# Vision tower on one core: the dense pixel buffer in pairs of patches, copied by two engines in six half pieces each

## The edit

`xd` becomes [partition, 128 pairs of patches, step, 2]: the two patches of a pair lie side by side for each step, and a pair's steps follow one another. A matmul reads its step as 128 pairs, each pair 42 elements after the one before. The copies go by thirds of the steps (7 steps, those of one channel's tail) and by halves of the patches (128 of 256). VectorE and ScalarE each copy six such pieces for each group, for group 0 too; each piece reads seven neighbouring columns of a patch and writes them two elements apart. The pieces have new slots: the first third in slots 4 and 5 of the round before, the second in slot 7 of the round before and slot 0, the last in slots 2 and 3 of the group's own round. A pixel buffer's reload waits for all twelve pieces.

```diff
-    T_AT = [4, 6]
     T_DONE = [4, 6, 8]
+    PIECES = 2
+    X_AT = {0: ((0, 1, 1),), 2: ((0, 2, 0),), 3: ((0, 2, 1),), 4: ((1, 0, 0),), 5: ((1, 0, 1),), 7: ((1, 1, 0),)}
-        xd = sb("xd", [T128, STEPS, GI * NPP])
+        xd = sb("xd", [T128, GI * NPP // 2, STEPS, 2])
 ... load_pixels, on the DMA queue of SyncE
-                eng.wait_ge(s_xm0, 8)
-                upto(eng, s_xm, 8, g - 3)
-                upto(eng, s_xq, C, g - 2)
+                upto(eng, s_xm, C * PIECES, g - 2)
+                upto(eng, s_xq, C * PIECES, g - 2)
 ... patch_products, on TensorE
-                    if s == s0:
-                        if g == 0:
-                            pe.wait_ge(s_xm0, slot + 1)
-                        upto(pe, s_xm, 8, g - 1, slot + 1)
                     if s == s0 or s % TAIL == 0:
-                        upto(pe, s_xq, C, g, s // TAIL + 1)
-                    mm = nc.tensor.matmul(ps_t[:, 0:GI * NPP], w_tok[0:KP, s, :], xd[0:KP, s, :],
+                        upto(pe, s_xm, C * PIECES, g, (s // TAIL + 1) * PIECES)
+                        upto(pe, s_xq, C * PIECES, g, (s // TAIL + 1) * PIECES)
+                    mm = nc.tensor.matmul(ps_t[:, 0:GI * NPP], w_tok[0:KP, s, :], xd[0:KP, :, s, :],
 ... ScalarE
-            def pixel_tail(g, c):
-                if c == 0:
+            def pixel_columns(g, c, k):
+                if c == 0 and k == 0:
                     act.wait_ge(s_x[g % 2], (g // 2 + 1) * 16 * C * GI)
-                upto(act, s_pt, 8, g - 1, T_DONE[c])
-                px = xbuf[g % 2].rearrange("p (a n) -> p n a", n=PS)
-                copy(xd[96:96 + PS, c * TAIL:(c + 1) * TAIL, :], px[32 * c:32 * c + PS, STEPS:PS, :], s_xq)
+                if k == 0:
+                    upto(act, s_pt, 8, g - 1, T_DONE[c])
+                px = xbuf[g % 2].rearrange("p (a r n) -> p a r n", r=2, n=PS)
+                dense = xd[:, :, :, :].rearrange("p a s r -> p a r s")
+                n = GI * NPP // 4
+                a0, s0 = k % 2 * n, c * TAIL
+                copy(dense[96:96 + PS, a0:a0 + n, :, s0:s0 + TAIL],
+                     px[32 * c:32 * c + PS, a0:a0 + n, :, STEPS:PS], s_xq)
-            pixel_tail(0, 0)
-            for k in range(4):
-                pixel_columns(0, k)
-            pixel_tail(0, 1)
-            for k in range(4, 8):
-                pixel_columns(0, k)
+            for k in range(PIECES):
+                pixel_columns(0, 0, k)
+            pixel_columns(0, 1, 0)
 ...
-                    if slot == 0 and T:
-                        pixel_tail(i, 2)
-                    if slot in T_AT and on(i, -1):
-                        pixel_tail(i + 1, T_AT.index(slot))
+                    for ahead, c, k in X_AT.get(slot, ()):
+                        if on(i, -ahead):
+                            pixel_columns(i + ahead, c, k)
 ... VectorE: the same loop over X_AT, three pieces of group 0 ahead of body(0, 0, 0), and
-                s0, n = sum(T_SLOT[:k]), T_SLOT[k]
-                upto(dve, s_pt, 8, g - 1, k + 1)
-                px = xbuf[g % 2].rearrange("p (a n) -> p n a", n=PS)
-                v.tensor_copy(xd[0:96, s0:s0 + n, :], px[0:96, s0:s0 + n, :]).then_inc(s_xm, 1)
+                px = xbuf[g % 2].rearrange("p (a r n) -> p a r n", r=2, n=PS)
+                dense = xd[:, :, :, :].rearrange("p a s r -> p a r s")
+                n = GI * NPP // 4
+                a0, s0 = k % 2 * n, c * TAIL
+                v.tensor_copy(dense[0:96, a0:a0 + n, :, s0:s0 + TAIL], px[0:96, a0:a0 + n, :, s0:s0 + TAIL]).then_inc(s_xm, 1)
```

More of the change, by code:

```diff
@@ L203, in vit_tower_kernel @@
         s_gapz = sem("blocks_zeroed")
+        s_xq = sem("pixel_tail_dense")
         s_xm = sem("pixel_columns_dense")
-        s_xm0 = sem("first_pixel_columns_dense")
-        s_xq = sem("pixel_tail_dense")
         s_pt = sem("patch_products_by_slot")
@@ L735, in _ @@
             bodies(sp, body)
-            upto(sp, s_xm, 8, G - 2)
-            upto(sp, s_xq, C, G - 1)
+            upto(sp, s_xm, C * PIECES, G - 1)
+            upto(sp, s_xq, C * PIECES, G - 1)
             sp.dma_start(w1_sb[:, :, 0:HID], w1.rearrange("e c n -> c e n")).then_inc(s_moew, 16)
@@ L1178, in _ @@
             act.preload_act_table(ACT.Exp)
-            def pixel_columns(g, k):
-                s0, n = sum(T_SLOT[:k]), T_SLOT[k]
-                px = xbuf[g % 2].rearrange("p (a n) -> p n a", n=PS)
-                copy(xd[0:96, s0:s0 + n, :], px[0:96, s0:s0 + n, :], s_xm0)
-            def pixel_tail(g, c):
-                if c == 0:
-                    act.wait_ge(s_x[g % 2], (g // 2 + 1) * 16 * C * GI)
-                upto(act, s_pt, 8, g - 1, T_DONE[c])
-                px = xbuf[g % 2].rearrange("p (a n) -> p n a", n=PS)
-                copy(xd[96:96 + PS, c * TAIL:(c + 1) * TAIL, :], px[32 * c:32 * c + PS, STEPS:PS, :], s_xq)
+            def pixel_columns(g, c, k):
+                if c == 0 and k == 0:
+                    act.wait_ge(s_x[g % 2], (g // 2 + 1) * 16 * C * GI)
+                if k == 0:
[6 more added lines that the diff above has]
+                     px[32 * c:32 * c + PS, a0:a0 + n, :, STEPS:PS], s_xq)
             def copy(dst, src, s):
                 nc.scalar.activation(dst, src, ACT.Copy).then_inc(s, 1)
-            pixel_tail(0, 0)
-            for k in range(4):
-                pixel_columns(0, k)
-            pixel_tail(0, 1)
-            for k in range(4, 8):
-                pixel_columns(0, k)
+            for k in range(PIECES):
+                pixel_columns(0, 0, k)
+            pixel_columns(0, 1, 0)
             def body(i, j, p):
@@ L1569, in body, with pixel_columns @@
                                             bg_bc[:, :].unsqueeze(1).broadcast_to([S, GI, E]), ALU.add).then_inc(s_gt, 1)
[L1570 to L1575, removed]
-                if k == 0:
-                    dve.wait_ge(s_x[g % 2], (g // 2 + 1) * 16 * C * GI)
-                s0, n = sum(T_SLOT[:k]), T_SLOT[k]
-                upto(dve, s_pt, 8, g - 1, k + 1)
-                px = xbuf[g % 2].rearrange("p (a n) -> p n a", n=PS)
-                v.tensor_copy(xd[0:96, s0:s0 + n, :], px[0:96, s0:s0 + n, :]).then_inc(s_xm, 1)
+                    for ahead, c, k in X_AT.get(slot, ()):
+                        if on(i, -ahead):
+                            pixel_columns(i + ahead, c, k)
+            def pixel_columns(g, c, k):
+                if c == 0 and k == 0:
+                    dve.wait_ge(s_x[g % 2], (g // 2 + 1) * 16 * C * GI)
+                if k == 0:
+                    upto(dve, s_pt, 8, g - 1, T_DONE[c])
+                px = xbuf[g % 2].rearrange("p (a r n) -> p a r n", r=2, n=PS)
[3 more added lines that the diff above has]
+                v.tensor_copy(dense[0:96, a0:a0 + n, :, s0:s0 + TAIL], px[0:96, a0:a0 + n, :, s0:s0 + TAIL]).then_inc(s_xm, 1)
             def weight_sums(g1, r):
```

## What the kernel has to compute

```python
def tok(X, W, b, class_token, pos_embed):          # X [64, 3, 224, 224], W [128, 2352]
    patches = X.reshape(B, C, 8, 28, 8, 28)
    patches = patches.transpose(0, 2, 4, 1, 3, 5).reshape(B, 64, 2352)   # 64 patches of 3 x 28 x 28
    tokens = jnp.einsum('bpi,hi->bph', patches, W) + b
    tokens = jnp.concatenate([cls, tokens], axis=1)                      # 65 tokens of 128
    return tokens * pos_embed[None, :, :]

h = tok(x, ...)
h = h + slice_attention(layernorm(h), ...)          # 8 heads, 32 slices
h = h + block(layernorm(h), ...)                    # self-attention, then a mixture of 8 experts, top 1
```

## Baseline

| what | value |
|---|---|
| time, median of 3 runs | 1091.77 us (1088.0 to 1094.27) |
| profiled execution, its own time | 1087.78 us |
| its span in the trace | 1085.6 us |
| busy over the span: TensorE / VectorE / ScalarE / GpSimd | 926.6 / 730.7 / 568.1 / 394.1 us |
| busy from 300 to 400 us: TensorE / VectorE / ScalarE / GpSimd | 92.65 / 77.46 / 56.87 / 35.80 us |
| granted TensorE clock from 300 to 400 us, share of full | 0.91 |
| `xd` copies: VectorE x120 / ScalarE x56 | 143.3 / 178.2 us |
| patch-product matmuls x672 | 210.2 us |
| chain that ended last: TensorE / VectorE / ScalarE | 47% / 22% / 2% |

### One profiled run, no edit

One profiled execution on the slowest core, in us unless ns is written; L12 is line 12 of the kernel. 1 busy time (PEld: TensorE's weight loads), 2 busy tenths in 40 slices (PEclk: granted clock), 3 DMA queues, 4 the chain that ended last, 5 costly groups with the idle time before them and its releaser, 6 DMA issues.

```text
span 1085.6 us, 19938 instructions
## 1 busy us (share of the span) xinstructions
PE 926.6 (85%) x6474; PEld 800.8 (74%) x6475; DVE 730.7 (67%) x2358; ACT 568.1 (52%) x1019; POOL 394.1 (36%) x495
## 2 busy tenths in 40 slices
PE   2678988999898989899999989898999888659881
PEld 1567877878787878778787878787797777558771
DVE  7286585685969696878787787859655565446662
ACT  1856466464746565655646464644424232148770
POOL 6010011222324242332424242524323344539995
PEclk9788869888988989898989898989858665569996
DMA  7784422404040312313040400000000050024334
GB/s 174 188 176 90 90 56 44 90 6 90 6 90 21 80 45 56 70 40 84 19 90 11 90 11 1 12 1 12 9 3 11 1 186 6 8 55 54 52 47 98
DMA packets 75761, 61.65 MB, mean 57 GB/s; under 512 B 8120, under 2 KB 72348, under 8 KB 75484
## 3 DMA queue, kind: packets, MB, share of 16 engines
q1 hardware_dynamic: 64684, 54.58, 21.5%
q0 software_dynamic: 7808, 4.83, 3.4%
q10 hardware_dynamic: 3184, 1.14, 0.6%
HBM read 51.45 MB, written 11.75 MB: 58 GB/s over the span
## 4 chain that ended last, share of the span: by engine, by line
PE 47%; DVE 22%; issue 12%; POOL 8%; SPq 5%; DMA 2%; ACT 2%; POOLq 0%; DVEq 0%; ACTq 0%
PE ps_t L902 7%; PE ps_a L946 5%; DVE xd L1582 4%; PE ps_s L913 4%; PE ps_e L933 4%; PE ps_a L963 4%; POOL rs_m L532 3%; PE ps_a L1060 3%; PE ps_a L977 3%; PE ps_a L1042 2%; PE ps_e L922 2%; DVE bd L1533 2%; SPq L474 2%; PE ps_a L1016 2%; PE ps_f L970 2%
## 5 line engine op out<-in xcount | busy, mean ns | idle before, releaser
L902 PE MATMUL ps_t<-xd,w_tok 124*128 124x256 f32 x672 | 210.2, 436 | 16.3 <-ACT xd L1194 16.3
L1194 ACT ACTIVATE xd<-arena 28x1792 f32<-28x1792 f32 (+2 forms) x56 | 178.2, 3193 | 13.1 <-DMA arena<-in_x 12.3
L1582 DVE COPY xd<-arena 96x512 f32<-96x512 f32 (+1 forms) x120 | 143.3, 1200 | 28.6 <-DMA arena<-in_x 25.1
L902 PEld LDWEIGHTS ps_t<-xd,w_tok 124*128 124x128 f32 x672 | 133.8, 216 | 37.2 <-issue 11.2
L1194 ACT ACTIVATE eT<-ps_e 65x260 f32<-65x260 f32 x128 | 49.1, 383 | 212.5 <-PE ps_e L922 211.0
L1539 DVE RECIPROCAL rcx<-ps_e 65x4 f32<-65x4 f32 x128 | 22.4, 175 | 155.1 <-PE ps_e L933 154.3
L810 POOL TENSOR_TENSOR km<-kT,head_mask 128x260 f32<-128x260 f32 x128 | 81.3, 641 | 124.8 <-PE ps_s L913 124.7
L913 PE MATMUL ps_s<-km,qT 128*65 128x260 f32 x256 | 97.7, 469 | 12.5 <-DVE e L1432 10.3
L922 PEld LDWEIGHTS ps_e<-ident,e 65*65 65x65 f32 x512 | 60.3, 173 | 60.0 <-issue 52.9
L933 PE MATMUL ps_e<-va,eT 65*65 65x17 f32 x1024 | 94.5, 228 | 10.1 <-ACT eT L1194 9.9
L933 PEld LDWEIGHTS ps_e<-va,eT 65*65 65x65 f32 x1024 | 87.5, 165 | 18.4 <-ACT eT L1194 14.6
(11 more groups left out here) (244 smaller groups left out, 2003.2 us busy)
## 6 DMA issues: line engine op xcount, KB each, us to landing
arena<-in_x SPq DMA_DIRECT2D x192, 196.0 KB
osb<-rows_by_expert SPq DMA_DIRECT2D x40, 66.0 KB, 1.9
h_rows<-h SPq DMA_DIRECT2D x16, 130.0 KB
out<-h_rows SPq DMA_DIRECT2D x1, 2080.0 KB, 8.8
arena<-in_L_ffn_W SPq DMA_DIRECT2D x1, 2048.0 KB, 9.7
arena<-in_L_tok_W SPq DMA_DIRECT2D x1, 1176.0 KB, 6.0
h_rows<-hT_all SPq DMA_DIRECT2D x2, 512.0 KB
rows_by_expert<-ts,pos_i POOLq DMA_INDIRECT x64, 2.2
```

The lines of the kernel that those rows point to most:

```text
L902: mm = nc.tensor.matmul(ps_t[:, 0:GI * NPP], w_tok[0:KP, s, :], xd[0:KP, s, :], start=(s == 0), stop=(s == STEPS - 1))
L1194: nc.scalar.activation(dst, src, ACT.Copy).then_inc(s, 1)
L1582: v.tensor_copy(xd[0:96, s0:s0 + n, :], px[0:96, s0:s0 + n, :]).then_inc(s_xm, 1)
```

## Forecast, written ahead of the run

Between 300 and 700 us neither TensorE nor VectorE alone was taken to set the pace; waits alternate. From 1091.8 us, 26 us over some 13 full groups and 3 us at the start, 29 together, gave 1063 us, range 1036 to 1093.

## Timing with the edit

Change in run time: -6.8%.

The changed kernel takes 1019.87 us (median of 4 runs, 1010.91 to 1030.83) against 1090.74 us before (4 runs): a ratio of 0.9321, 95% interval 0.9248 to 0.9394. That is 71 us less, where 29 us less had been forecast. The longest run after, 1030.83 us, is a slow one and stands outside the ratio; by the ratio the gain is 74 us.

What follows compares the result with a forecast made beforehand.

Steps and rivals of the forecast that it cites:

- The copies get cheaper, and the sum goes by VectorE's: Pixel copies, slots 4 to 7: four long VectorE copies (6.2 us) become three pieces (3.0 us), up to 3.2 us per group.
- A piece costs 1.0 us on either engine: Pixel copies: 896 elements take 1.0 us; per group VectorE spends 6.0 instead of 9.6 us, ScalarE 6.0 instead of 10.5.
- TensorE's idle time of 3.4 us a round caps the gain, so 2.0 us a round: Full groups: TensorE idles 7.3%, about 3.4 of 47 us, capping the gain; 2.0 us over some 13 groups, 26 us.
- ScalarE has no term of its own: ScalarE's pixel copies: costed at 6.0 instead of 10.5 us per group, while the per-group gain was taken from VectorE's stretch.
- Three us at the start, from sharing group 0: Kernel start: ScalarE alone made group 0 dense before the change; 3 us counted as gained there.
- The matmul's reads of pairs might double its time: Patch matmul: pairs 42 elements apart might double its 428 ns, adding 288 us, some 1350 us; called unlikely, slower overall 0.18.
- The later reload of the pixel buffers has time to land: Pixel load: starts some three slots later but has most of a round left to land; no time counted.

## Afterwards

### Why the prediction was wrong in size: two copies and a clock in one round

The main cause of the gain of 71 us is the copying time of both engines together. With the old layout and slots, but both engines copying half of the patches (VectorE's copies at 4.8 instead of 9.6 us a round, ScalarE's tails, its part of the columns, at 1.84 instead of 3.49 us each), the kernel took 1028.65 us against 1091.23: 62.6 of the 71 us. VectorE's half alone gave 33 us, ScalarE's alone 5 to 9; the two do more together than their sum. A round here is one group of four images further in the pipeline.

The total of that kernel agrees better than its parts. Where the clock stayed at 0.95 to 0.98 its full rounds took 45.1 to 45.4 us, as short as those of the change. But other rounds fell to 0.79 and took 53.7, so that its last nine rounds gained 22 us where those of the change gained 43; it made up for that in its first six. So the copying time accounts for the short rounds, and what else the change does to keep the clock up in all of them is not shown.

Point by point:

- *The copies get cheaper, and the sum goes by VectorE's.* Right as far as it went. With VectorE's pieces slowed from 0.76 to 1.21 us each in the changed kernel, 28 us were lost; with ScalarE's slowed from 1.12 to 1.87 us, 10 us. But VectorE's cheaper copies alone are not the gain: halved in the old kernel they gave 33 us.
- *A piece costs 1.0 us on either engine.* Too dear for VectorE (0.76 us in the middle of the kernel, 0.64 the usual one), close for ScalarE (1.12). VectorE spends 4.6 us a round, not 6.0, against 9.6 before. The price was laid to reads 28 elements apart, about 2 ns an element; VectorE's copies of 512 elements, with the same reads, had taken 621 ns, 1.2 an element, in the rows that it drew on.
- *TensorE's idle time of 3.4 us a round caps the gain, so 2.0 us a round.* This is the step that failed. A full round fell by some 5 us, from 51.2 to between 45.6 and 46.5, more than the cap itself. TensorE's idle time gave 1.6 us of it; the larger part, 3.5 us, came out of its busy time, 47.6 us a round before and 44.1 after. The cap took TensorE's 92.7% as work that cannot shrink. But 10.2 of the 51.2 us a round were spent at 1.2 GHz, and there its busy time is long because its clock is low: 54 matmul records in 10.2 us, 98 in the next 10.1 us at 2.4 GHz. The granted clock of 0.91 stood in the table ahead of the prediction and was put into no term. With extra matmuls in TensorE's waits, and the copies as dear as before, rounds at full clock took 48.6 us and those at 0.93 took 51.4; with ScalarE's copying halved, 48.1 at full clock and 51.1 at 0.90. By these rounds the half-speed stretch was worth some 2.6 to 3.0 us a round in kernels with the old copies. The change took most of it away: from 300 to 650 us its granted clock is 0.97, against 0.90 before. Half-speed time of 10.2 us a round before and some 2.8 after is, by an estimate from these clocks, 3.7 us of busy time less at the same work, near the 3.5 measured.
- *What the copies give directly.* From 48.6 us at full clock, in the kernel with nine more matmuls a round, or 48.1 with ScalarE's copying halved, to 45.7 at full clock after the change: an estimate of 2.4 to 2.9 us a round, more than the 2.0 that had been counted for the whole.
- *ScalarE has no term of its own.* It was costed (10.5 to 6.0 us a round) and then left out of the sum, which followed VectorE's part of the chain of waits; ScalarE held 2% of the whole chain. That was so only as long as VectorE held the round. With VectorE's copying halved, TensorE waited 3.6 us a round for copies of the exponentials that stood behind a tail of 3.46 us; with both halved, 0.2 us. The length of one piece seems to count more than the sum: in the changed kernel six pieces of 1.87 us, 11.2 us a round, cost only 10 us in all. Their slots differ too, so length and place were not told apart.
- *Three us at the start, from sharing group 0.* It was 2.9 us at the first group's tokens (54.8 to 51.9 us), though by another way: VectorE stood 11.0 us behind a load of constants before its first pixel copy, and the first patch product began at 38.9 us instead of 28.1. The gain came from running without breaks after that: ScalarE alone had copied group 0 in 21.2 us; now it copies its six pieces in 6.3 us and VectorE its six in 3.3. That the sum comes out at the 3 us forecast, with an 11.0 us wait that nobody counted, is luck.
- *The matmul's reads of pairs might double its time.* They did not: the median record of the patch product takes 403 instead of 379 ns, 6% more, and the product's sum stays at 210 us.
- *The later reload of the pixel buffers has time to land.* It had: from 300 to 650 us neither VectorE nor TensorE waits for a load.

The new layout, slots and halves were not shown to gain anything by themselves. With both engines' copies fully dear in them (VectorE's dearer than before, 11.1 against 9.6 us a round) the time scattered from 1077.71 to 1117.74 us, against 1088.35 for the kernel before, measured beside it. The 9 us between 1028.65 and 1019.87 us may be theirs, or that of the half-speed stretches that some rounds of the kernel with both halves kept, or nothing, since the intervals of the two ratios overlap (0.9354 to 0.9461 and 0.9248 to 0.9394); this stays open. What holds the clock up was not isolated either: in the old kernel, at a mean clock of 0.831, eleven small matmuls a round left it at 0.832, nine large ones took it to 0.870.

### What to carry to other kernels

A busy share of TensorE is no cap on a gain as long as the granted clock of that stretch is below 1: split a round's time into waits, half-speed time and work at full clock before saying what a faster neighbour can give. Look past the first releaser, too: an engine that is off the chain can become the next wait as soon as the first shrinks, as ScalarE did here with 3.6 us a round, and there look at the length of its longest single piece beside its sum. Where a run says that one part alone gives half, run both parts together before giving the rest to something else, and compare the rounds as well as the total.

### What the runs showed of the hardware

VectorE's copy time went by the shape of the walk, from 0.71 to 2.07 ns per element for the same fp32 copy between buffers: 896 elements in 0.636 us with reads of seven neighbours and writes two elements apart; 1.11 us with reads 28 elements apart and writes in pairs; 1.86 us with both jumping; and before the change 512 elements (two steps) in 0.62 us but 768 (three steps) in 1.55 us, though both read 28 elements apart and write without a gap. The Trainium skill, "VectorE: DVE Perf Modes", section "Mode 2×_2P — use both read ports for one tensor", says that a copy within SBUF can stream two halves of its pattern at once if the outermost dimension is even, or odd and the same on both sides. Two steps against three agrees with that, if the three steps of the gapless side count as one run of 768. A run agrees: when only half of the patches were copied, the three steps no longer touched, and 384 elements took 0.62 us on average (0.52 to 0.75), less than half of the 1.55 us of 768. The section does not account for the walk that jumps on both sides, seven steps outermost, at 1.86 us.

One of VectorE's six pieces a round takes 1.35 us instead of 0.64. It is the one that starts 0.2 us into GpSimd's product of 65 x 512 (timeline of after: start us, us, what):

```profile
392.05 1.04 POOL L865 TENSOR_TENSOR w<-w,mx 65x512 f32<-65x512 f32 x1 [3.37 <-DVE mx L1583]
...
392.25 1.35 DVE L1575 COPY xd<-arena 96x896 f32<-96x896 f32 x1
```

It ends at 393.60 us, 0.51 us after GpSimd's instruction, near a usual piece's length. The Trainium skill, "SBUF — State Buffer", section "Who interferes with whom", says that VectorE in a two-port mode shares a port pair with GpSimd, and that whoever issues first holds it for the whole instruction. The trace agrees; the long three-step copies of before (1.48 to 1.60 us) showed no such step.

The cheap copies seem to hold up GpSimd in turn. Two other pieces a round run beside a short instruction of GpSimd on 65 x 4 elements and keep their usual 0.64 us; GpSimd's takes some 1.58 us beside one of them and 1.32 beside the other, where it took 1.01 to 1.04 beside the long copies of before. The mean of the first of the two from 300 to 650 us, before and after (half of those counted run beside a copy, and durations on GpSimd are rough):

```profile
L802 POOL TENSOR_TENSOR rs_f<-ve_f,mhalf 65x4 f32<-65x4 f32 x14 | 14.3, 1022 | 80.1 <-DVE ve_f L1401 80.1
...
L801 POOL TENSOR_TENSOR rs_f<-ve_f,mhalf 65x4 f32<-65x4 f32 x15 | 19.7, 1312 | 75.2 <-DVE ve_f L1392 75.2
```

In one of the two GpSimd's instruction starts 0.06 us ahead of the copy, so that by the starts in the trace the order of issue does not settle every case.
